# Two heads stacked in an output product, and expert routing weights repeated by DMA from a device scratch

## The chip, the core and the metric

The kernel runs on one core of a Trainium2 chip: TensorE (PE, its weight loads listed as PEld), VectorE (DVE), ScalarE (ACT), GpSimd (POOL) and SyncE (SP), which here only issues DMAs. The metric is the device time of one execution in microseconds; lower is better. Durations below come from one profiled execution of the kernel before.

## The reference

The input x has 4 batches of 256 tokens of width 256. Two layers follow, each an attention and a mixture of experts, each added to x after a layer norm.

- Layer 0 attention: 16 heads of 16, with quantised query and output projections.
- Layer 0 experts: 8 experts of width 256. Every token gets 8 routing weights: `out = einsum('bte,betd->btd', weights, e_out)`, where `e_out` is the down product of `silu(gate) * up`.
- Layer 1 attention ("second attention", latent): 16 heads of 128 with compressed queries (96) and keys and values (64): `out = einsum('bhqk,bkhd->bqhd', attn, v).reshape(...)`, then `out @ W_o`, with `v = kv_c @ W_uv`.
- Layer 1 block: a grouped attention (4 groups of 8 heads), then 32 experts of width 128, of which each token uses 8, and a shared expert of weight one: `act = silu(g) * u; moe = einsum('tei,te,eih->th', act, wfull, Wd)`.

## The kernel before

The program runs five stages one after the other: quantised attention, `experts` of layer 0, `latent_attention`, `grouped_attention`, `experts` of layer 1. Engines are ordered by semaphores written out by hand, and each engine executes its own instruction list in order. Nearly every float32 product is split into a high and a low part and done as three matmuls (`split3`, L76 to L78).

**Experts** (`experts`, L911). The work is cut into units of 128 hidden columns: 16 units in layer 0 (two per expert), 33 in layer 1 (one per expert, and the shared one). A unit's 384 KB of weights come into one of two `stage` buffers by an SP DMA (L995); ACT makes the high half `w_hi` (L1048), POOL the low half `w_lo` (L1022). SP loads unit v+2 when unit v has been split (L993 and L994). The 1024 tokens are taken in two chunks of 512 columns. For chunk n of the running count, PE forms the gate product (L1236) and the up product (L1240) in one PSUM bank each, and then the *weight row*: a bfloat16 matmul (L1247) of a 0/1 selector with the transposed routing weights (three bfloat16 parts, `wT`), which leaves the unit's routing weight for every token on all 128 partitions of a third bank. ACT applies silu (L1078). DVE multiplies up by silu (`gu`, L1185), then the weight row by `gu` (`act_f`, L1188). ACT rounds to `act_hi` (L1080) and DVE subtracts to `act_lo` (L1190). The down product (L1257, twelve 256-column matmuls) accumulates in four banks over all units; PE does it one chunk late, so its order is gate and up of chunk n+1, weight row n+1, down of chunk n.

ACT's order in `run_units` (L1297) matters: both chunks of units in turn, where the split of unit v+1's weights (`refill`, L1048) stands right behind the `act_hi` of unit v's first chunk. The split also waits until the down products of unit v-1 have read the buffer.

Before the units, the routing weights `wfull` are computed on DVE (L1106 to L1162), cut into three bfloat16 parts (L1171 to L1175), transposed by PE (L1271) and copied (L1178). In layer 0 the stage also prepares the latent attention: 12 products (`LatentSetup.product`), the last 8 of which multiply W_uv by W_o for two heads each; ACT copies each twice (L846, L847) and POOL subtracts (L896).

**Latent attention** (L1319). Four batches times four groups of four heads. For each group PE projects the queries (L1587), transposes the probabilities of the group before (L1623), transposes the queries (L1596), attends (L1632), scores the next group (L1609, L1611) and applies the output product (L1642, 24 matmuls of 256 columns). The values have 64 columns, held twice on 128 partitions, as [high, low]; the `c` product of a head has its rows twice in the same way. DVE rotates the queries (L1511 to L1514, operands in SBUF) and takes the maxima; POOL normalises the probabilities (L1441) and adds the rotated halves (L1438).

Loops over groups and units run as hardware loops (`Fori`) on each engine, with the last rounds written out.

Of the kernel before, what the change touches and what calls it, by code (L numbers as in the profile page):

```python
# [14 lines left out]
P = 128  # L15
# [50 lines left out]
def wait_from_one(eng, sem, value):  # L66

    if not isinstance(value, int) or value > 0:
        eng.wait_ge(sem, value)
# [18 lines left out]
def pipelined(eng, outer, inner, begin, step, finish):  # L88

    def within(o, i, renew=False):
        step(Group(o * inner + i, o, i), Group(o * inner + i + 1, o, i + 1), edge=False, renew=renew)

    begin(Group(0, 0, 0))
    with eng.Fori(0, outer - 1) as o:
        with eng.Fori(0, inner - 2) as i:
            within(o, i)
        within(o, inner - 2, renew=True)
        step(Group(o * inner + inner - 1, o, inner - 1), Group(o * inner + inner, o + 1, 0), edge=True, renew=False)  # L100
    last = outer - 1
    with eng.Fori(0, inner - 1) as i:
        within(last, i)
    finish(Group(outer * inner - 1, last, inner - 1))
# [122 lines left out]
def quantised_attention(env, latent):  # L227
# [4 lines left out]
    with ExitStack() as mem:  # L232
# [175 lines left out]
        with ExitStack() as loop:  # L408
# [35 lines left out]
            def _(pool):  # L444
# [19 lines left out]
                with pool.Fori(0, GROUPS - 1) as i:  # L464
                    parts(i + 2)
                    values(i + 1)

            @block.scalar
            def _(act):
# [29 lines left out]
                with act.Fori(0, GROUPS - 1) as i:  # L499
                    group(i + 1)  # L500
# [80 lines left out]
            def _(pe):  # L581
# [10 lines left out]
                def scores(g):  # L592
                    pe.wait_ge(s_Ta, 2 * g.n + 2)
                    pe.wait_ge(s_Tv, g.n + 1)
                    for u in range(4):
# [3 lines left out]
                                      2 * g.n + u // 2 - 1 if not isinstance(g.n, int) or g.n else 0)  # L599
# [111 lines left out]
class LatentSetup:  # L711
# [31 lines left out]
    def keep(self, mem):  # L743
# [7 lines left out]
        self.c_hi, self.c_lo = sb("c_hi", [P, H1, D], F32R), sb("c_lo", [P, H1, D], F32R)  # L751
# [18 lines left out]
    PRODUCTS = 12  # L770
# [4 lines left out]
    def product(self, n):  # L775
# [6 lines left out]
        heads = slice(2 * n - 8, 2 * n - 6)  # L782
        view = lambda v: v.rearrange("p (h d) -> p h d", h=2)
        return view(self.bank(n)[:]), view(self.exact[n % 2][:]), self.c_hi[:, heads, :], self.c_lo[:, heads, :], 1.0
# [17 lines left out]
    def tensor_products(self, pe):  # L802
        for n in range(self.PRODUCTS):
# [4 lines left out]
            if n < 4:  # L808
                for j in range(4):
                    h = 4 * n + j  # L810
                    last = pe.matmul(self.bank(n)[0:QC, j * KVC:(j + 1) * KVC], self.uqT[:, h, :], self.ukT[:, h, :],
                                     start=True, stop=True)
            else:
                for j in range(2):
                    h = 2 * n - 8 + j
                    last = pe.matmul(self.bank(n)[:, j * D:(j + 1) * D], self.uvT2[:, h, :], self.wo[:, h, :],
                                     start=True, stop=True)
# [93 lines left out]
def experts(env, tag, layer, latent=None, out=None):  # L911
# [11 lines left out]
    with ExitStack() as mem:  # L923
# [9 lines left out]
        NS = 8 if layer == 0 else RW  # L933
# [3 lines left out]
        wpart = sb("wpart", [P, NT, 3, RW], BF16)  # L937
        wrest = sb("wrest", [P, NT, RW])
        wT = sb("wT", [3 * RW, TOK], BF16)
# [4 lines left out]
        gu = sb("gate_up", [P, CH])  # L944
# [12 lines left out]
        s_sel, s_out = sem("selector_loaded"), sem("result_stored")  # L957
# [4 lines left out]
        s_wpart, s_wTp, s_wT = sem("w_parts_ready"), sem("wT_in_psum"), sem("wT_ready")  # L962
        s_hi, s_lo = sem("unit_hi_ready"), sem("unit_lo_ready")
        s_gate, s_up, s_wb = sem("gate_in_psum"), sem("up_in_psum"), sem("w_rows_in_psum")
        s_sg, s_gu, s_act = sem("silu_ready"), sem("gate_up_ready"), sem("act_ready")
# [5 lines left out]
        GATE, UP, WB, X7 = env.bank[4:8]  # L971
# [8 lines left out]
        def _(sp):  # L980
# [8 lines left out]
            sp.dma_start(sel[:], dram["sel"][:, 0:NS * P]).then_inc(s_sel, 16)  # L989

            def load(u, j, it):

                sp.wait_ge(s_hi, 2 * it + j + 1)  # L993
                sp.wait_ge(s_lo, 2 * it + j + 1)  # L994
                sp.dma_start(stage[j][:], weights[u]).then_inc(s_stage[j], 16)  # L995

            with sp.Fori(0, (UNITS - 2) // 2) as it:
                for j in range(2):
                    load(2 * it + 2 + j, j, it)
            if UNITS % 2:  # L1000
                load(UNITS - 1, 0, (UNITS - 3) // 2)
# [9 lines left out]
        def _(pool):  # L1011
# [18 lines left out]
            with pool.Fori(0, (UNITS - 2) // 2) as it:  # L1030
# [6 lines left out]
        def _(act):  # L1037
# [17 lines left out]
            norm.scalar_hi(act, [GATE, UP], h_hi)  # L1055
            if latent is not None:
                latent.scalar_keys(act)
            for c in range(NC):
                act.wait_ge(s_lg, c + 1)
                act.activation(logitT[:, c * CH:(c + 1) * CH], [WB, X7][c][0:32, :], ACT.Copy).then_inc(s_lgc, 1)  # L1060
# [7 lines left out]
            else:  # L1068
                act.wait_ge(s_lgt, 1)
                act.activation(score[:], WB[:, 0:NT * 32].rearrange("p (t e) -> p t e", e=32),  # L1070
                               ACT.Sigmoid).then_inc(s_sc, 1)

            def unit(n):
# [3 lines left out]
                wait_from_one(act, s_gu, n)  # L1077
                act.activation(sg[:], GATE[:], ACT.Silu).then_inc(s_sg, 1)  # L1078
# [7 lines left out]
        def _(dve):  # L1086
# [3 lines left out]
            norm.vector_lo(dve, [GATE, UP], h_hi, h_lo)  # L1090
# [15 lines left out]
            if layer == 0:  # L1106
# [6 lines left out]
                dve.tensor_scalar(inh, WB[:, 0:NT * 32].rearrange("p (t e) -> p t e", e=32)[:, :, 0:E],  # L1113
# [31 lines left out]
                link(dve.tensor_tensor(wfull[:, :, 0:E], in_zone_w[:], row(total[:], E), ALU.mult))  # L1145
            else:
# [14 lines left out]
                link(dve.tensor_tensor(wfull[:, :, 0:E], score[:], row(total[:], E), ALU.mult))  # L1161
                link(dve.memset(wfull[:, :, E:E + 1], 1.0))  # L1162

            steps = [0]

            def step(ins):
                steps[0] += 1
                ins.then_inc(s_wpart, 1)
                dve.wait_ge(s_wpart, steps[0])

            step(dve.tensor_copy(wpart[:, :, 0, :], wfull[:]))  # L1171
            step(dve.tensor_tensor(wrest[:], wfull[:], wpart[:, :, 0, :], ALU.subtract))
            step(dve.tensor_copy(wpart[:, :, 1, :], wrest[:]))
            step(dve.tensor_tensor(wfull[:], wrest[:], wpart[:, :, 1, :], ALU.subtract))
            step(dve.tensor_copy(wpart[:, :, 2, :], wfull[:]))  # L1175
            for h in range(2):
                dve.wait_ge(s_wTp, h + 1)
                dve.tensor_copy(wT[:, h * CH:(h + 1) * CH],  # L1178
                                [WB, X7][h][:].bitcast(BF16)[0:3 * RW, 0:CH]).then_inc(s_wT, 1)

            def unit(n):
                n, c = n
                dve.wait_ge(s_up, n + 1)
                dve.wait_ge(s_sg, n + 1)
                dve.tensor_tensor(gu[:], UP[:], sg[:], ALU.mult).then_inc(s_gu, 1)  # L1185
                dve.wait_ge(s_wb, n + 1)
                dve.wait_ge(s_gu, n + 1)
                dve.tensor_tensor(act_f[:], WB[:], gu[:], ALU.mult).then_inc(s_act, 1)  # L1188
# [14 lines left out]
        def _(pe):  # L1203
            if latent is not None:
                latent.tensor_latent(pe)
            norm.tensor_transpose(pe, [GATE, UP])
# [3 lines left out]
            for c in range(NC):  # L1210
                pe.wait_ge(norm.s_lo, 2 * c + 2)
                cols = slice(c * CH, (c + 1) * CH)
                for k in range(KD):
                    last = split3(pe, [WB, X7][c][:], (wr_hi[:, k, :], wr_lo[:, k, :]),
# [3 lines left out]
            for t in range(NT):  # L1218
                last = pe.transpose(WB[:, t * 32:(t + 1) * 32], logitT[:, tokens(t)], env.ident[0:32, 0:32])
# [8 lines left out]
            def gate_up_part(u, c, j, n):  # L1228
# [5 lines left out]
                wait_from_one(pe, s_sg, n)  # L1234
                for k in range(KD):
                    last = split3(pe, GATE[:], (gate_w(w_hi[j], k), gate_w(w_lo[j], k)), h[k], k == 0, k == KD - 1)  # L1236
                last.then_inc(s_gate, 1)
                wait_from_one(pe, s_gu, n)
                for k in range(KD):
                    last = split3(pe, UP[:], (up_w(w_hi[j], k), up_w(w_lo[j], k)), h[k], k == 0, k == KD - 1)  # L1240
                last.then_inc(s_up, 1)

            def weight_rows(c, n, e):

                cols = slice(c * CH, (c + 1) * CH)
# [1025 lines left out]
```

## Time and profile before

| what | value |
|---|---|
| three runs, us | 1531.75, 1531.86, 1533.88 (median 1531.86) |
| span of the profiled execution, first to last instruction | 1529.8 us |
| the profiled execution's own time | not listed; the runs lie 2.0 to 4.1 us above the span |
| mean granted TensorE clock | 0.949 |
| PE busy | 1361.3 us (89%) |
| DVE busy | 1023.1 us (67%) |
| ACT busy | 782.1 us (51%) |
| POOL busy | 478.6 us (31%) |
| instructions | 27029 |
| DMA, mean over the span | 28 GB/s, 42.46 MB |

By stage, about: quantised attention to 226 us, experts of layer 0 to 418, latent attention to 671, grouped attention to 1201, experts of layer 1 to the end. A busy share is a mean over stages with different limits, and a busy PE is not PE at its peak: matmuls are pipelined and their ends are modelled, so the distance between the starts of two matmuls tells more than the duration of one. What an edit is worth is read from the wait that ends last in its stage.

### The profile page before, as it was taken

How to read it: one execution, taken by the hardware profiler on the slowest of the kernel's cores; microseconds unless marked ns; L12 is line 12 of the kernel's file. 1: busy time of each engine (PE TensorE's matmuls, PEld its weight loads, DVE VectorE, ACT ScalarE, POOL GpSimd, SP SyncE). 2: the span in 40 equal slices, each digit the busy share in tenths (PEclk: the TensorE clock that was granted, in tenths of full speed). 3: DMA queues.
4: the chain of work that ended last, by engine and by line, in shares of the span. 5: the costliest groups of instructions: out<-in, count | busy, mean ns of one | idle time of the engine just before them, and what ended most of it. 6: DMA issues, size and time to landing. Idle time of an engine off the chain costs nothing. (4 is left out here: it accounts for less than half of the span.)

```text
span 1529.8 us, 27029 instructions
## 1 busy us (share of the span) xinstructions
PE 1361.3 (89%) x8480; PEld 1151.2 (75%) x8480; DVE 1023.1 (67%) x2085; ACT 782.1 (51%) x2027; POOL 478.6 (31%) x603
## 2 busy tenths in 40 slices
PE   3799957999879999944999999999999689999998
PEld 2577735888658877833988898898889578888887
DVE  7688878544567787765778677777787554444444
ACT  2466626333246666643666576657656533333332
POOL 2311127112124334433334345426433302112111
PEclk8899977999979999986999999999999799999999
DMA  6000001111000000011001000000000201111111
GB/s 266 1 1 0 0 8 44 29 43 41 11 1 1 0 0 0 1 73 63 1 0 36 29 0 34 28 0 0 0 1 0 71 21 41 51 41 41 51 41 38
DMA packets 13281, 42.46 MB, mean 28 GB/s; under 512 B 2246, under 2 KB 3846, under 8 KB 11465
## 3 DMA queue, kind: packets, MB, share of 16 engines
q1 hardware_dynamic: 13228, 41.85, 8.2%
q8 instruction: 22, 0.36, 0.1%
q14 instruction: 31, 0.25, 0.1%
HBM read 40.79 MB, written 1.05 MB: 27 GB/s over the span
## 5 line engine op out<-in xcount | busy, mean ns | idle before, releaser
L1022 POOL TENSOR_TENSOR f_w_lo<-f_stage,f_w_hi 128x768 fp32r<-128x768 f32 x49 | 90.7, 1852 | 351.5 <-ACT f_w_hi L1048 351.5
L1803 POOL TENSOR_TENSOR ga_prob<-ga_prob,ga_rinv 128x128 f32<-128x128 f32 (+1 forms) x256 | 120.3, 508 | 191.0 <-DVE ga_rinv L1954 191.0
L1080 ACT ACTIVATE f_act_hi<-f_act_f 128x512 fp32r<-128x512 f32 x98 | 61.9, 632 | 230.2 <-DVE f_act_f L1188 230.2
L1185 DVE TENSOR_TENSOR f_gate_up<-bank,f_silu_gate 128x512 f32<-128x512 f32 x98 | 67.8, 691 | 145.4 <-PE bank L78 145.4
L76 PE MATMUL bank<-f_h_hi,f_w_hi 128*128 128x512 f32 x392 | 156.4, 399 | 0.0
L77 PE MATMUL bank<-f_h_lo,f_w_hi 128*128 128x512 f32 x392 | 155.1, 396 | 0.0
L78 PE MATMUL bank<-f_h_hi,f_w_lo 128*128 128x512 f32 x392 | 153.9, 393 | 0.0
L76 PE MATMUL bank<-f_w_hi,f_act_hi 128*128 128x256 f32 x392 | 129.0, 329 | 2.6 <-DVE f_act_lo L1190 2.6
L1190 DVE TENSOR_TENSOR f_act_lo<-f_act_f,f_act_hi 128x512 fp32r<-128x512 f32 x98 | 67.9, 693 | 68.4 <-ACT f_act_hi L1080 68.4
L78 PE MATMUL bank<-f_w_hi,f_act_lo 128*128 128x256 f32 x392 | 110.9, 283 | 0.0
L77 PE MATMUL bank<-f_w_lo,f_act_hi 128*128 128x256 f32 x392 | 110.7, 282 | 0.0
L1873 ACT ACTIVATE ga_prob<-bank,ga_nmax 128x128 f32<-128x128 f32 (+1 forms) x256 | 103.4, 443 | 0.0
L1441 POOL TENSOR_TENSOR la_prob<-la_prob,la_rinv 128x512 f32<-128x512 f32 x64 | 64.7, 1043 | 113.5 <-DVE la_rinv L1526 113.5
L1919 DVE TENSOR_TENSOR ga_pT_lo<-bank,ga_pT_hi 128x384 fp32r<-128x384 f32 x128 | 63.9, 551 | 45.2 <-ACT ga_pT_hi L1852 45.0
L76 PE MATMUL bank<-ga_T_hi 128*128 128x256 f32 x256 | 93.3, 364 | 0.2 <-DVE ga_T_lo L1947 0.2
L1078 ACT ACTIVATE f_silu_gate<-bank 128x512 f32<-128x512 f32 x98 | 58.7, 599 | 57.4 <-PE bank L78 57.3
L78 PEld LDWEIGHTS bank<-f_h_hi,f_w_lo 128*128 128x128 f32 x392 | 74.5, 190 | 16.5
L76 PE MATMUL bank<-ga_w_hi,ga_hs_hi 128*128 128x512 f32 (+1 forms) x192 | 76.4, 398 | 10.8 <-ACT ga_qkv L1848 7.3
L76 PEld LDWEIGHTS bank<-f_h_hi,f_w_hi 128*128 128x128 f32 x392 | 75.1, 192 | 13.7 <-issue 0.3
L1960 DVE TENSOR_REDUCE ga_nmax<-bank 128x1 f32<-128x128 f32 (+1 forms) x256 | 78.3, 351 | 10.2 <-PE bank L2097 10.2
L77 PEld LDWEIGHTS bank<-f_h_lo,f_w_hi 128*128 128x128 f32 x392 | 75.2, 192 | 12.1
L76 PEld LDWEIGHTS bank<-f_w_hi,f_act_hi 128*128 128x128 f32 x392 | 75.7, 193 | 3.0 <-DVE f_act_lo L1190 3.0
(367 smaller groups left out, 4394.6 us busy)
## 6 DMA issues: line engine op xcount, KB each, us to landing
f_stage<-in_f_weights SPq DMA_DIRECT2D x49, 384.0 KB, 3.1
ga_stage_w<-in_ga_w SPq DMA_DIRECT2D x4, 1280.0 KB, 5.6
ga_stage_wo<-in_ga_wo SPq DMA_DIRECT2D x4, 1024.0 KB, 5.0
la_wo<-in_la_wo SPq DMA_DIRECT2D x1, 2048.0 KB, 15.7
x<-in_x SPq DMA_DIRECT2D x1, 1024.0 KB, 4.9
la_ctxT<-in_ctxT SPq DMA_DIRECT2D x1, 1024.0 KB, 6.8
qa_mask<-in_mask SPq DMA_DIRECT2D x1, 1024.0 KB, 10.5
la_uvT<-in_uvT SPq DMA_DIRECT2D x1, 1024.0 KB, 11.3
```

The costliest lines, as they stand in the source:

```text
L76: pe.matmul(out, ah, bh, start=start, stop=False, skip_group_check=True)
L77: pe.matmul(out, ah, bl, start=False, stop=False, skip_group_check=True)
L78: return pe.matmul(out, al, bh, start=False, stop=stop, skip_group_check=True)
L1022: pool.tensor_tensor(w_lo[j][:], stage[j][:], w_hi[j][:].bitcast(F32), ALU.subtract).then_inc(s_lo, 1)
L1080: act.activation(act_hi[c][:], act_f[:], ACT.Copy).then_inc(s_ahi, 1)
L1185: dve.tensor_tensor(gu[:], UP[:], sg[:], ALU.mult).then_inc(s_gu, 1)
L1190: dve.tensor_tensor(act_lo[c][:], act_f[:], act_hi[c][:].bitcast(F32), ALU.subtract).then_inc(s_alo, 1)
L1441: pool.tensor_tensor(prob[:, u], prob[:, u], rinv[:, u, :].unsqueeze(2).broadcast_to([P, 2, S]), ALU.mult).then_inc(s_prob, 1)
L1803: pool.tensor_tensor(prob[:, h, cols], prob[:, h, cols], rinv[:, h, t:t + 1].broadcast_to([P, cols.stop - cols.start]), ALU.mult).then_inc ...
L1873: act.activation(prob[:, h, cols], bank[4 + h % 4][:, t * S:t * S + (t + 1) * P], ACT.Exp, bias=nmax[:, h, t:t + 1], accum_out=rsum[:, h, ...
L1919: dve.tensor_tensor(pT_lo[:, h, :], TURNED[h][:, 0:S + P], pT_hi[:, h, :].bitcast(F32), ALU.subtract).then_inc(s_pTl, 1)
L1960: dve.tensor_reduce(nmax[:, h, t:t + 1], bank[4 + h % 4][:, t * S:t * S + (t + 1) * P], AX_X, ALU.max, negate=True).then_inc(s_max, 1)
```

## The change

Three things change.

1. **Weight rows.** The selector, the bfloat16 parts and the matmul per chunk go. `wfull` is transposed in float32 and copied to `wT` [33, 1024]; SP stores it to a scratch tensor in device memory and, for each expert, loads one 4 KB row onto 128 partitions (`wb`, two buffers of 512 KB). DVE multiplies the row by silu (`sgw`), then up by that. In SP's list `load_rows` stands behind `load`. Gate and up get two PSUM banks each.
2. **Output product.** The two heads of a pair stand on partitions 0 to 63 and 64 to 127: `c` is held once per pair (8 products instead of 12 in layer 0), and the output product takes 12 matmuls for a group instead of 24. For that ACT copies the low-part rows of the attention output, DVE adds them to the high-part rows (four 64x256 additions), ACT rounds the sum and POOL subtracts.
3. **Loops.** Every `Fori` becomes a Python loop, written out in full.

```diff
     begin(Group(0, 0, 0))
-    with eng.Fori(0, outer - 1) as o:
...
+    for n in range(outer * inner - 1):
+        cur, nxt = Group(n, n // inner, n % inner), Group(n + 1, (n + 1) // inner, (n + 1) % inner)
+        step(cur, nxt, edge=nxt.inner == 0, renew=cur.inner == inner - 2 and cur.outer < outer - 1)
...
-    PRODUCTS = 12
+    PRODUCTS = 8
...
+                for j in range(4):
+                    h = 4 * n - 16 + j
+                    last = pe.matmul(self.bank(n)[:, j // 2 * D:(j // 2 + 1) * D], self.uvT2[:, h, :], self.wo[:, h, :],
+                                     start=j % 2 == 0, stop=j % 2 == 1)
...
-        sel = sb("sel", [3 * RW, NS * P], BF16)
+        wT = sb("wT", [RW, TOK])
+        w_dram = nc.dram_tensor(f"{tag}_w_rows", (RW, TOK), F32, kind="Internal").ap()
+        wb = [sb(f"wb{j}", [P, TOK]) for j in range(2)]
...
-        GATE, UP, WB, X7 = env.bank[4:8]
+        GATE, UP = env.bank[4:8:2], env.bank[5:8:2]
+        FREE = [GATE[1], UP[1]]
+        PER = 2 if layer == 0 else 1
+        ROWS = UNITS // PER
...
+            def load(u):
+
+                sp.wait_ge(s_hi, u - 1)
+                sp.wait_ge(s_lo, u - 1)
+                sp.dma_start(stage[u % 2][:], weights[u]).then_inc(s_stage[u % 2], 16)
+
+            def load_rows(r):
+
+                if r >= 2:
+                    sp.wait_ge(s_act, NC * PER * (r - 1))
+                sp.dma_start(wb[r % 2][:], w_dram[r:r + 1, :].broadcast_to([P, TOK])).then_inc(s_wbl[r % 2], 16)
+
+            for u in (2, 3):
+                load(u)
+            sp.wait_ge(s_wT, 2)
+            sp.dma_start(w_dram, wT[:]).then_inc(s_wd, 16)
+            sp.wait_ge(s_wd, 16)
+            for r in range(2):
+                load_rows(r)
+            for u in range(UNITS):
+                if u + 4 < UNITS:
+                    load(u + 4)
+                if u % PER == PER - 1 and u // PER + 2 < ROWS:
+                    load_rows(u // PER + 2)
...
-            step(dve.tensor_copy(wpart[:, :, 0, :], wfull[:]))
...
+                dve.tensor_copy(wT[:, h * CH:(h + 1) * CH], FREE[h][0:RW, :]).then_inc(s_wT, 1)
...
+                r = n // (NC * PER)
+                dve.wait_ge(s_wbl[r % 2], 16 * (r // 2) + 16)
+                dve.wait_ge(s_sg, n + 1)
+                dve.tensor_tensor(sgw[:], wb[r % 2][:, c * CH:(c + 1) * CH], sg[:], ALU.mult).then_inc(s_sgw, 1)
                 dve.wait_ge(s_up, n + 1)
-                dve.tensor_tensor(gu[:], UP[:], sg[:], ALU.mult).then_inc(s_gu, 1)
-                dve.wait_ge(s_wb, n + 1)
-                dve.tensor_tensor(act_f[:], WB[:], gu[:], ALU.mult).then_inc(s_act, 1)
+                dve.wait_ge(s_sgw, n + 1)
+                dve.tensor_tensor(act_f[:], UP[c][:], sgw[:], ALU.mult).then_inc(s_act, 1)
...
-            def weight_rows(c, n, e):
-                pe.matmul(WB[:], sel[:, bass.ds(e * P, P)], wT[:, cols], start=True, stop=True).then_inc(s_wb, 1)
...
+            def outputs_low(n):
+                for p in range(2):
+                    pool.wait_ge(s_oh, 2 * n + p + 1)
+                    pool.tensor_tensor(oT_lo[:, p], oT[:, p], oT_hi[:, p].bitcast(F32), ALU.subtract).then_inc(s_ol, 1)
...
+            for n in range(0, B * NG - 1):
+                rope_sum(n + 1)
+                outputs_low(n)
+                normalise(n + 1)
...
+                    act.activation(o_low[KVC:, p], bank[6 + p][KVC:, :], ACT.Copy).then_inc(s_olow, 1)
+                for p in range(2):
+                    act.wait_ge(s_oT, 4 * n + 2 * p + 2)
+                    act.activation(oT_hi[:, p], oT[:, p], ACT.Copy).then_inc(s_oh, 1)
...
+                    for j in range(2):
+                        cols = slice(j * S, (j + 1) * S)
+                        dve.tensor_tensor(oT[j * KVC:(j + 1) * KVC, p], bank[6 + p][0:KVC, cols], o_low[KVC:, p, cols],
+                                          ALU.add).then_inc(s_oT, 1)
...
-                    for h in range(HG):
-                        last = split3(pe, Y[:, t * D:(t + 1) * D], (oT_hi[:, h, tokens(t)], oT_lo[:, h, tokens(t)]),
+                    for p in range(2):
+                        last = split3(pe, Y[:, t * D:(t + 1) * D], (oT_hi[:, p, tokens(t)], oT_lo[:, p, tokens(t)]),
...
```

## Rows read from the trace of the kernel before

**Rows 1.** Windows view, two stretches: length, busy time (count) per engine, granted clock, DMA share, GB/s.

```profile
465.00:671.00 206.00, 189.31 (x1348) 164.57 (x1345) 156.95 (x334) 130.14 (x367) 78.19 (x84) 1.00 0.00 0
...
1240.00:1520.00 280.00, 280.00 (x1585) 235.57 (x1584) 131.52 (x190) 101.44 (x159) 57.16 (x31) 1.00 0.14 41
```

**Rows 2.** Timeline, PE around one weight-row matmul (L1247), layer 1: start, us, engine, line, operation.

```profile
1299.64 0.39 PE L78 MATMUL bank<-f_h_hi,f_w_lo 128*128 128x512 f32 x1
...
1299.87 0.39 PE L1247 MATMUL bank<-f_wT,f_sel 99*128 99x512 bf16 x1
...
1300.22 0.28 PE L77 MATMUL bank<-f_w_lo,f_act_hi 128*128 128x256 f32 x1
...
1308.69 0.39 PE L1247 MATMUL bank<-f_wT,f_sel 99*128 99x512 bf16 x1
```

**Rows 3.** Waits of SyncE's DMA queue: total us, times, longest us.

```profile
SPq L994 <- POOL f_w_lo L1022: 412.6, 45, 47.1
```

**Rows 4.** Timeline, layer 1, steady units: POOL, SP, DVE and ACT legs of one unit.

```profile
1298.70 1.84 POOL L1022 TENSOR_TENSOR f_w_lo<-f_stage,f_w_hi 128x768 fp32r<-128x768 f32 x1 [6.99 <-ACT f_w_hi L1048]
...
1300.77 0.33 SPq L995 DMA_DIRECT2D f_stage<-in_f_weights  x1
...
1304.48 0.69 DVE L1185 TENSOR_TENSOR f_gate_up<-bank,f_silu_gate 128x512 f32<-128x512 f32 x1 [1.42 <-PE bank L78]
...
1305.27 0.69 DVE L1188 TENSOR_TENSOR f_act_f<-bank,f_gate_up 128x512 f32<-128x512 f32 x1
...
1306.00 0.63 ACT L1080 ACTIVATE f_act_hi<-f_act_f 128x512 fp32r<-128x512 f32 x1 [2.28 <-DVE f_act_f L1188]
...
1306.54 0.83 ACT L1048 ACTIVATE f_w_hi<-f_stage 128x768 fp32r<-128x768 f32 x1
...
1307.53 1.84 POOL L1022 TENSOR_TENSOR f_w_lo<-f_stage,f_w_hi 128x768 fp32r<-128x768 f32 x1 [6.97 <-ACT f_w_hi L1048]
```

**Rows 5.** DMA issues: out<-in, engine, operation, count, KB each, median us from issue to landing.

```profile
f_stage<-in_f_weights SPq DMA_DIRECT2D x49, 384.0 KB, 3.1
...
ga_stage_wo<-in_ga_wo SPq DMA_DIRECT2D x4, 1024.0 KB, 5.0
...
out<-x SPq DMA_DIRECT2D x4, 256.0 KB, 2.5
...
f_wr<-in_f_wr SPq DMA_DIRECT2D x2, 128.0 KB, 1.9
```

**Rows 6.** Timeline, starts of the expert stages: routing weights, transposes, first down matmuls (layers 1, 0).

```profile
1228.83 0.42 DVE L1161 TENSOR_TENSOR f_wfull<-f_score,f_total 128x256 f32<-128x256 f32 x1
...
1231.38 1.09 PE L1271 MATMUL bank<-ident_bf,f_wpart 128*99 128x128 bf16 x8 [4.19 <-DVE f_wpart L1175]
...
1238.12 0.47 PE L76 MATMUL bank<-f_w_hi,f_act_hi 128*128 128x256 f32 x1
...
276.42 0.47 PE L76 MATMUL bank<-f_w_hi,f_act_hi 128*128 128x256 f32 x1
```

**Rows 7.** Windows view at layer 1's start; source view of L896 (ns min/median/max).

```profile
1233.00:1235.00 2.00, 2.00 (x5) 1.62 (x6) 1.23 (x2) 0.63 (x1) 0.00 (x0) 0.50 0.00 0
...
L896 POOL TENSOR_TENSOR la_c_lo<-la_exact,la_c_hi x8: 1259/1264/1500, 256.4 to 265.7; 128x512 fp32r<-128x512 f32 x8
```

**Rows 8.** Timeline, latent attention, one group: projection, rotation, attend, output, normalisation.

```profile
561.44 0.40 PE L76 MATMUL bank<-la_wa_hi,la_qs_hi 96*128 x1
...
562.97 0.42 DVE L1511 TENSOR_TENSOR la_rot_a<-la_q,la_key_cos 128x256 f32<-128x256 f32 x1 [0.64 <-ACT la_q L1453]
...
567.02 0.47 PE L1632 MATMUL bank<-la_pT_hi,la_vs 128*128 128x512 f32 x1 [0.43 <-DVE la_pT_lo L1540]
...
572.71 0.36 PE L76 MATMUL bank<-la_c_hi,la_oT_hi 128*128 x1
...
572.88 4.04 POOL L1441 TENSOR_TENSOR la_prob<-la_prob,la_rinv 128x512 f32<-128x512 f32 x4 [6.99 <-DVE la_rinv L1526]
```

**Rows 9.** Source view of L1512: ns min/median/max, first and last start.

```profile
L1512 DVE TENSOR_TENSOR la_rot_b<-la_q,la_key_sin x32: 284/810/1122, 434.8 to 649.1; 128x128 f32<-128x128 f32 x32
```

More of the change, by code:

```diff
@@ L66, in wait_from_one @@
 def wait_from_one(eng, sem, value):
-    if not isinstance(value, int) or value > 0:
+    if value > 0:
         eng.wait_ge(sem, value)
@@ L88, in pipelined @@
 def pipelined(eng, outer, inner, begin, step, finish):
-    def within(o, i, renew=False):
-        step(Group(o * inner + i, o, i), Group(o * inner + i + 1, o, i + 1), edge=False, renew=renew)
     begin(Group(0, 0, 0))
-    with eng.Fori(0, outer - 1) as o:
[L97 to L104, printed above, removed]
+    for n in range(outer * inner - 1):
+        cur, nxt = Group(n, n // inner, n % inner), Group(n + 1, (n + 1) // inner, (n + 1) % inner)
+        step(cur, nxt, edge=nxt.inner == 0, renew=cur.inner == inner - 2 and cur.outer < outer - 1)
+    finish(Group(outer * inner - 1, outer - 1, inner - 1))
 class Norm:
@@ L463, in _ @@
                 parts(1)
-                with pool.Fori(0, GROUPS - 1) as i:
+                for i in range(0, GROUPS - 1):
                     parts(i + 2)
@@ L498, in _ @@
                 group(0)
-                with act.Fori(0, GROUPS - 1) as i:
+                for i in range(0, GROUPS - 1):
                     group(i + 1)
@@ L955, in experts @@
             best = sb("best", [P, NT, 8])
-        s_sel, s_out = sem("selector_loaded"), sem("result_stored")
+        s_out = sem("result_stored")
+        s_wd, s_wbl = sem("w_rows_stored"), [sem(f"w_rows_loaded{j}") for j in range(2)]
         s_const, s_wr, s_stage = sem("const_loaded"), sem("wr_split"), [sem(f"stage_loaded{j}") for j in range(2)]
@@ L1029, in _ @@
                 latent.gpsimd_products(pool)
-            with pool.Fori(0, (UNITS - 2) // 2) as it:
+            for it in range(0, (UNITS - 2) // 2):
                 for j in range(2):
@@ L1059, in _ @@
                 act.wait_ge(s_lg, c + 1)
-                act.activation(logitT[:, c * CH:(c + 1) * CH], [WB, X7][c][0:32, :], ACT.Copy).then_inc(s_lgc, 1)
+                act.activation(logitT[:, c * CH:(c + 1) * CH], FREE[c][0:32, :], ACT.Copy).then_inc(s_lgc, 1)
             if layer == 0:
@@ L1076, in unit @@
                 act.wait_ge(s_gate, n + 1)
-                wait_from_one(act, s_gu, n)
-                act.activation(sg[:], GATE[:], ACT.Silu).then_inc(s_sg, 1)
+                wait_from_one(act, s_sgw, n)
+                act.activation(sg[:], GATE[c][:], ACT.Silu).then_inc(s_sg, 1)
                 act.wait_ge(s_act, n + 1)
@@ L1300, in run_units @@
     unit((0, 0))
-    with eng.Fori(0, loops) as it:
+    for it in range(0, loops):
         for j in range(2):
@@ L1434, in _, with rope_sum @@
         def _(pool):
-            def group(n):
+            def rope_sum(n):
                 for t in range(2):
@@ L1574, in finish @@
                 pT_low(last.n)
-                outputs_low(last.n)
+                outputs_summed(last.n)
                 residual(last.n, last.outer)
@@ L1784, in _ @@
         def _(sp):
-            with sp.Fori(0, NKV - 1) as g:
+            for g in range(0, NKV - 1):
                 sp.wait_ge(s_whi, NCH * g + NCH)
```

143 lines of the change are left out of this document (47 added, 96 removed).

## The prediction

> **What bounds the kernel now.** I read the windows first, since the share of the whole span mixes five stages. In the experts of layer 1 and in the latent attention [rows 1] PE is busy for 280.00 of 280 us and 189.31 of 206 us, and the granted clock is 1.00: both stages run at the pace of PE's own list, and a matmul taken out of either is a gain, so long as nothing else becomes late. Next, the timeline around one weight-row matmul [rows 2]: it starts 0.23 us after the matmul before it, and 0.35 us lie between its start and that of the second down product. One down product of 256 columns takes 0.117 us (that is the spacing inside a run of them), so the weight row costs PE 0.35 - 0.117 = 0.23 us. From one unit to the next 1308.69 - 1299.87 = 8.82 us pass; without its two weight rows a unit would be 8.82 - 0.47 = 8.36 us. Over 98 chunks this is 22.8 us, the gain if PE stays the bound.
>
> Third, the queue of SP, because the weight rows move there. SP waits for POOL's `w_lo` 45 times, 412.6 us in all [rows 3]: its loads are not free to run ahead, each is tied to the end of a split. That costs nothing now, since the transfer then has a whole unit to land in. The question is what is put behind it.
>
> **Weight rows, layer 1: a loop closes.** In the new list `load(u+4)` waits until unit u+2 is split, and `load_rows(u+2)` stands behind it. So the row of unit v is issued only when `w_lo` of the same unit v is done, with a 384 KB load ahead of it. That split stands on ACT behind the `act_hi` of the first chunk of unit v-1, which now needs the row of unit v-1. The legs of the circle [rows 4]: DVE's first product to its second 1305.27 - 1304.48 = 0.79 us; to `act_hi` 0.73; to `w_hi` 0.54; to `w_lo` 0.99; `w_lo` itself 1.84; its end (1298.70 + 1.84 = 1300.54) to SP's issue 0.23. Together 5.12 us. Then the load and the row must land, and the next `sgw` starts.
>
> The price of that landing is not in the trace, so I bound it [rows 5]. The row alone (128 x 4 KB = 512 KB) lies between 384 KB at 3.1 us and 1024 KB at 5.0: 3.1 + 128/640 x 1.9 = 3.5. Low end: the load ahead costs the row nothing, so that 3.5 plus one more issue of about 0.3 stands, and it could even be 3.1, as for 384 KB. High end: one after the other, 3.1 + 3.5 = 6.6. I take both as one transfer of 896 KB, 3.1 + 512/640 x 1.9 = 4.6 us, because the two large rows show that more bytes cost much less than a second fixed time. The circle is then 5.12 + 4.6 = 9.75 us, above both 8.36 and the present 8.82. The rows become the bound of the stage: 28 steps x (9.75 - 8.82) = +26. In the other five units the row is there in time (two are loaded ahead), at 5 x -0.47 = -2.3.
>
> The Trainium skill, "DMA: Bandwidth & Descriptors", section "Anatomy of one DMA — SWDGE (gpsimd) path", gives about 2.0 us fixed plus bytes at 436 GB/s, fitted there for DMAs that GpSimd issues. By that 896 KB would land in some 4.1 us, an estimate by that page, the circle would be 9.2 us and the sum about 14 us smaller, still slower than before. No run so far shows which of the two holds for a row that 128 partitions read from the same place.
>
> **Start of layer 1.** The five steps of splitting the weights into bfloat16 parts lie between 1228.83 and 1231.38 [rows 6] and go: 2 us sooner. In their place stand a store of 132 KB (about 1.9 us, by the 128 KB row of [rows 5]; 2.5 by the 256 KB one) and a row of 3.5 us, with a copy and two issues, before the first `sgw`. The first down product, now at 1238.12, comes at about 1240.5. PE has only a chunk of products in hand then. At 1233 to 1235 the clock granted is 0.50 (1.2 GHz) and five matmuls take 2 us [rows 7]; a new wait keeps it there for longer. I take +4 us, bounds 0 and +7. Sum of layer 1: +26 - 2.3 + 4 = **+27.5**.
>
> **Layer 0.** There a row serves two units, and is asked for a unit ahead: from the split of the unit before to the first chunk that needs it some 8 us are spare, against 4.6 of landing. PE remains the bound: 30 chunks x -0.233 = -7. POOL's eight subtractions of 1.26 us [rows 7] become four and the stage could start about 5 us sooner, but the store and the row stand on the same path, and its first down product at 276.42 [rows 6] moves little; with the clock, +4. Sum **-3**, bounds -12 and +3.
>
> **Latent attention.** Twelve 256-column matmuls go from each group, 12 x 0.117 = 1.40 us, 16 x 1.40 = 22 us if PE alone counted. One group [rows 8]: projection 561.44, rotation on DVE 562.97 (+1.53), attend 567.02, output product 572.71, 24 x 0.117 = 2.81 us long, so the next projection starts at 575.52 and the period is 14.08 us. POOL's last normalisation ends at 572.88 + 4.04 = 576.92, now 1.40 us after that start, and before the rotation wants to begin. With the output product shorter the projection starts 2.80 us ahead of POOL's end, and the rotation meets POOL. That such meetings cost shows in the rotation's second multiply, two SBUF operands [rows 9]: 284 ns at best, 810 ns in the median. So I let the rotation wait until POOL is through: it starts 2.80 us after the projection instead of 1.53, and 1.27 of the 1.40 us are lost. Left are 0.13 x 15 = **-2**; if the wait does not come, -1.2 to -1.4 a group, -18 to -21.
>
> The Trainium skill, "SBUF — State Buffer", section "Who interferes with whom", says that a DVE instruction with two SBUF inputs and a GpSimd instruction that reads SBUF exclude each other for the length of the earlier one. By that rule the gain is the -2, without it the -18; the median against the minimum in [rows 9] agrees with the rule.
>
> The new steps there are two copies of the low rows on ACT, four additions on DVE, two roundings on ACT and two subtractions on POOL instead of two on each of ACT and DVE. They lie between attend and output, beside PE's scores of the next group (attend to output is 5.69 us, [rows 8]), and POOL does its two ahead of normalising. I cost them at nothing; were that cover gone, some 2 us a group by my estimate (a 512-column DVE step is 0.69 us [rows 4]), 30 in all.
>
> **Loops.** Written-out code against hardware loops: the matmul spacing shows no gap at a loop's end, so 0, bounds -3 and +3. Nothing else moves.
>
> **Sum.** +27.5 - 3 - 2 = +22.5. The profiled execution's span is 1529.8 us, and the runs lie 2.0 to 4.1 us above it (its own time is not listed); the changed span would be about 1552. On the median of the runs, 1531.86 + 22.5 = **1554 us**.
>
> **Rivals.**
>
> *A, the other side: rows in time.* The circle decides from 8.36 us, a landing of 3.25 us: up to there, with the row's bytes costing the load behind almost nothing, PE stays the bound. For it: 3.1 us for 384 KB is already close. Against it: the row stands behind a load and has more bytes than it. Layer 1 would give 32 x -0.47 + 4 = -11, layer 0 -3, latent attention -2: 1516, or 1500 with the whole latent gain. Break-even of the steady part is a landing of 3.7 us.
>
> *B, late rows, and the latent attention gets its -18.* The collision of [rows 9] would then be hidden or the rotation fitted in between POOL's operations. The blocked median speaks against it. 1554 - 16 = 1538.
>
> *C, rows far later.* 128 reads of one 4 KB line may be slower than a plain load; no row shows it. With 6.6 us of landing the circle is 11.7 us, 28 x 2.9 = +81 and the time about 1610; with PE idle for a fifth of each unit the clock may fall as well. From 11 us a unit on I count it here, 1590 and up.
>
> *D, the change does not act:* the rows arrive so that the loss and the gains cancel, within 3 us of the time before.
>
> **How the numbers follow.** The forecast (late rows, 9.0 to 11 us a unit, latent attention near 0) has 0.55: the circle is read from the code and five of its legs from rows, only the landing is open. B has 0.12, C 0.12, A 0.18, D 0.03. B gives a slower kernel at most landings. So faster by over 0.2% is A, 0.18; slower is the forecast, B and C, 0.78 after a little for ends that meet zero; between, 0.04. (0.2%, 3 us, is about what a measurement of this kernel can tell from no change.) The range leaves out most of C and the better half of A: 1522 to 1590; the forecast's own is 1534 to 1590 (9.0 to 11 us a unit).
>
> **What would show it.** In layer 1, weight-row matmuls gone, 8.36 us of PE work in a unit of 9.2 to 11 us, DVE waiting at `sgw` for SP's row, and the row issued right behind the load after `w_lo`. A landing under 3.3 us and PE at 280 of 280 would prove A. In latent attention a period near 13.9 us with the second rotation multiply longer than 810 ns in the median; 12.7 us would prove B. In layer 0, chunks of 4.18 us without waits. What would make me wrong first is the landing time: each 1 us of it is 28 us of the sum.

## The result, and the profile after

The changed kernel takes **1545.5 us** (median of four runs, 1542.4 to 1547.8) against 1531.95 for the kernel before (four runs): ratio 1.0082, 95% interval 1.0069 to 1.0096, or 13.5 us slower. The profiled execution's span is 1543.6 us.

First the windows of the changed kernel in the two stages, latent attention and layer 1's experts (columns as in [rows 1]; the first stretch is as long as that of [rows 1] and 3 us earlier, as the stage is).

```profile
462.00:668.00 206.00, 175.34 (x1162) 146.16 (x1162) 171.31 (x364) 142.00 (x394) 100.92 (x113) 0.98 0.00 1
1240.00:1520.00 280.00, 262.36 (x1407) 216.50 (x1407) 154.79 (x175) 86.73 (x145) 53.90 (x30) 0.99 0.28 98
```

PE has become idle in both: 262.36 of 280 us in the experts, 175.34 of 206 in the latent attention, where the twelve matmuls taken out of each group have become waiting time rather than a shorter group. The waits of layer 1 (engine, line, what it waited for: total us, times, longest) name the new bound, and the DMA issues give its landing:

```profile
DVE f_silu_weighted L1180 <- DMA f_wb<-f_w_rows: 66.0, 30, 6.0
```

```profile
f_wb<-f_w_rows SPq DMA_DIRECT2D x41, 512.0 KB, 4.1
f_stage<-in_f_weights SPq DMA_DIRECT2D x49, 384.0 KB, 3.1
```

DVE waits for the row 30 times, 66 us, once at the start of the stage and then in 29 turns of the circle. The timeline of one turn of the circle answers to [rows 4]:

```profile
1314.12 0.69 DVE L1180 TENSOR_TENSOR f_silu_weighted<-f_wb,f_silu_gate 128x512 f32<-128x512 f32 x1 [4.67 <-DMA f_wb<-f_w_rows]
1314.92 0.69 DVE L1183 TENSOR_TENSOR f_act_f<-bank,f_silu_weighted 128x512 f32<-128x512 f32 x1
1315.64 0.63 ACT L1087 ACTIVATE f_act_hi<-f_act_f 128x512 fp32r<-128x512 f32 x1 [6.43 <-DVE f_act_f L1183]
1316.18 0.83 ACT L1055 ACTIVATE f_w_hi<-f_stage 128x768 fp32r<-128x768 f32 x1
...
1317.08 1.82 POOL L1029 TENSOR_TENSOR f_w_lo<-f_stage,f_w_hi 128x768 fp32r<-128x768 f32 x1 [10.36 <-ACT f_w_hi L1055]
1317.59 1.86 DVE L1180 TENSOR_TENSOR f_silu_weighted<-f_wb,f_silu_gate 128x512 f32<-128x512 f32 x1 [0.59 <-ACT f_silu_gate L1085]
1318.98 0.33 SPq L989 DMA_DIRECT2D f_stage<-in_f_weights  x1
1319.35 0.43 SPq L995 DMA_DIRECT2D f_wb<-f_w_rows  x1
...
1323.62 0.69 DVE L1180 TENSOR_TENSOR f_silu_weighted<-f_wb,f_silu_gate 128x512 f32<-128x512 f32 x1 [1.98 <-DMA f_wb<-f_w_rows]
```

Each step releases the next: product, `act_f`, `act_hi`, split on ACT, split on POOL, load, row, and the next product 1323.62 - 1314.12 = 9.50 us later. Over the 29 turns that end in such a wait the median is 9.36 us: 0.80 + 0.73 + 0.54 + 0.91 + 1.84 + 0.07 + 0.38 for the legs, in that order, and 4.10 from the row's issue to the product (medians of the starts and ends in the timeline, leg by leg).

The first product of the stage and the first of its last unit stand here for the kernel before, then for the changed one:

```profile
1232.85 0.68 DVE L1185 TENSOR_TENSOR f_gate_up<-bank,f_silu_gate 128x512 f32<-128x512 f32 x1
...
1516.32 0.69 DVE L1185 TENSOR_TENSOR f_gate_up<-bank,f_silu_gate 128x512 f32<-128x512 f32 x1 [1.53 <-PE bank L78]
```

```profile
1227.33 0.69 DVE L1180 TENSOR_TENSOR f_silu_weighted<-f_wb,f_silu_gate 128x512 f32<-128x512 f32 x1 [5.99 <-DMA f_wb<-f_w_rows]
...
1530.59 0.69 DVE L1180 TENSOR_TENSOR f_silu_weighted<-f_wb,f_silu_gate 128x512 f32<-128x512 f32 x1 [0.71 <-ACT f_silu_gate L1085]
```

The 32 units between them took 283.5 us before and 303.3 after. The routing weights, whose last multiply starts at 1228.83 before [rows 6] and 1218.9 after, are 4.0 and 8.4 us ahead of the first product. So layer 1 loses 19.8 + 4.4 us and wins 0.5 at the end: +23.7. It starts 9.9 us earlier than before, though: 3.2 us are won by the end of layer 0 (first projection at 429.59 against 432.79), almost nothing in the latent attention as a whole (239.0 us in both, from that projection to the first instruction of the grouped attention: 2.2 are won between its first and its last rotation, and 2.1 are lost behind the last one), and 6.7 from there to the routing weights, where the change has nothing but written-out loops. (The 4.6 us in the expectation of `e3_loops_only` below were counted from the last rotation.)

### The profile page after: what moved, and what is told of

Same layout as the page of the kernel before. It is cut to its first block and busy times, and to the rows that moved or that the text cites. A ratio compares the mean times of both kernels' runs of the same rounds, so it can differ in the third digit from the quotient of the medians.

```text
span 1543.6 us, 22500 instructions
## 1 busy us (share of the span) xinstructions
PE 1341.8 (87%) x8188; PEld 1129.7 (73%) x8190; DVE 1079.1 (70%) x2107; ACT 786.3 (51%) x2051; POOL 498.1 (32%) x631
## 5 line engine op out<-in xcount | busy, mean ns | idle before, releaser
L1180 DVE TENSOR_TENSOR f_silu_weighted<-f_wb,f_silu_gate 128x512 f32<-128x512 f32 x98 | 110.5, 1128 | 132.6 <-DMA f_wb<-f_w_rows 72.1
L76 PE MATMUL bank<-f_h_hi,f_w_hi 128*128 128x512 f32 x392 | 161.3, 411 | 7.8 <-POOL f_w_lo L1029 6.0
L78 PE MATMUL bank<-f_h_hi,f_w_lo 128*128 128x512 f32 x392 | 157.0, 401 | 0.0
L76 PE MATMUL bank<-f_w_hi,f_act_hi 128*128 128x256 f32 x392 | 115.2, 294 | 22.6 <-DVE f_act_lo L1185 22.0
L77 PEld LDWEIGHTS bank<-f_w_lo,f_act_hi 128*128 128x128 f32 x392 | 76.1, 194 | 1.8
L78 PEld LDWEIGHTS bank<-f_w_hi,f_act_lo 128*128 128x128 f32 x392 | 76.2, 194 | 0.0
```

What stands on the lines that cost most here:

```text
L76: pe.matmul(out, ah, bh, start=start, stop=False, skip_group_check=True)
L77: pe.matmul(out, ah, bl, start=False, stop=False, skip_group_check=True)
L78: return pe.matmul(out, al, bh, start=False, stop=stop, skip_group_check=True)
L1180: dve.tensor_tensor(sgw[:], wb[r % 2][:, c * CH:(c + 1) * CH], sg[:], ALU.mult).then_inc(s_sgw, 1)
```

## Experiments

### The circle in SP's queue

**Row ahead of the load, as early as its buffer allows** (`e1_row_first`):

```diff
-                if u + 4 < UNITS:
-                    load(u + 4)
                 if u % PER == PER - 1 and u // PER + 2 < ROWS:
                     load_rows(u // PER + 2)
+                if u + 4 < UNITS:
+                    load(u + 4)
```

> The changed kernel, with one swap in SP's list: the row of unit u+2 is asked for ahead of the load of unit u+4, so as soon as the products of unit u have freed its buffer. Theory (the circle load, row, first chunk, split is what costs, and nothing of the row's 512 KB itself): a row then has some 12 us to land in, PE is the bound of layer 1's experts at 8.36 us a unit, its 32 steps take 268 us instead of 304, and the time is 1545 - 36 = 1509 us (1504 to 1514). Rival (the bytes are the cost: 512 KB more per unit slow the weight loads, or VectorE's product with the row, blocked for up to 1.9 us by GpSimd's subtraction, sets the pace): units stay at 9 us or more, the time above 1530.

Measured: 1515.7 us, 0.9881 of the kernel before (0.9866 to 0.9895), 30 us less than the changed kernel. Its windows view, its waits and two starts of units:

```profile
1240.00:1460.00 220.00, 220.00 (x1247) 192.41 (x1246) 122.07 (x155) 85.84 (x130) 47.98 (x26) 1.00 0.34 106
```

```profile
DVE f_silu_weighted L1180 <- DMA f_wb<-f_w_rows: 6.1, 1, 6.1
```

```profile
1410.78 0.69 DVE L1180 TENSOR_TENSOR f_silu_weighted<-f_wb,f_silu_gate 128x512 f32<-128x512 f32 x1 [0.78 <-ACT f_silu_gate L1085]
1415.02 1.27 DVE L1180 TENSOR_TENSOR f_silu_weighted<-f_wb,f_silu_gate 128x512 f32<-128x512 f32 x1 [1.37 <-ACT f_silu_gate L1085]
1419.26 0.69 DVE L1180 TENSOR_TENSOR f_silu_weighted<-f_wb,f_silu_gate 128x512 f32<-128x512 f32 x1 [0.78 <-ACT f_silu_gate L1085]
```

PE is busy throughout again, and of 30 waits for a row one is left, at the start. The same bytes move, at a higher rate (106 GB/s). So the loss lay in the place of the row in SP's list, not in its 512 KB; the rival falls. The time is 2 us above the end of my interval: a unit at PE's own pace is 8.48 us here (1419.26 - 1410.78), not 8.36, since the gate and up products lie 0.234 us apart and not 0.229 as in the kernel before.

**Row behind its own split, but ahead of the load** (`e2_row_then_load`):

```diff
-                if u + 4 < UNITS:
+                if layer == 0 and u + 4 < UNITS:
                     load(u + 4)
+                if layer and u + 4 < UNITS:
+                    sp.wait_ge(s_lo, u + 3)
                 if u % PER == PER - 1 and u // PER + 2 < ROWS:
                     load_rows(u // PER + 2)
+                if layer and u + 4 < UNITS:
+                    load(u + 4)
```

> The changed kernel, layer 1: the row still waits until its own unit is split, but goes ahead of the load instead of behind it. The other legs of the circle are 4.89 us with the issue. Theory (what makes the row late is the load ahead of it): the row alone lands in about 3.5 us, the circle is 8.4 us, near PE's own 8.36, and the time is near 1510. Rival (128 partitions that read one 4 KB row are slow by themselves, and the 4.1 us from issue to landing stay): 4.89 + 4.1 = 9.0 us a unit, 0.4 less than the median of 9.36, and about 1530.

Measured in a single run: 1531.5 us; the median unit is 8.77 us. Issue to landing, in the middle of the stage, and then for the last row of the changed kernel (issued at 1521.07), which has no other transfer of the program beside it:

```profile
f_wb<-f_w_rows SPq DMA_DIRECT2D x20, 512.0 KB, 3.9
f_stage<-in_f_weights SPq DMA_DIRECT2D x20, 384.0 KB, 4.5
```

```profile
f_wb<-f_w_rows SPq DMA_DIRECT2D x1, 512.0 KB, 3.4
```

The unit lies between the theory's 8.4 and the rival's 9.0, the time at the rival's. But the rival's cause does not follow: the row is not alone here either, since the load is issued 0.41 us behind it, and that load now needs 4.5 us instead of 3.1. Seven rows of these kernels had no other transfer of the program beside them; they landed in 3.3 to 3.9 us, 3.38 in the median, which is what I had interpolated from plain loads (3.5). So a row read by 128 partitions is not slow by itself: alone it needs 3.4 us, ahead of a load 3.9 and behind one 4.1. The load ahead costs the circle 0.6 us more than the load behind (9.36 - 8.77): the later issue, 0.38, and 0.2 of landing.

### The latent attention

**Rotation reads PSUM** (`e4_rot_psum`, from the changed kernel; all three multiplies alike):

```diff
+                    qp = bank[t][:].rearrange("p (h f) -> p h f", h=HG)
-                    dve.tensor_tensor(rot_a[:, t], q[:, t, :, KVC:], cs(key_cos, 0, RD), ALU.mult).then_inc(s_rot, 1)
+                    dve.tensor_tensor(rot_a[:, t], qp[:, :, KVC:], cs(key_cos, 0, RD), ALU.mult).then_inc(s_rot, 1)
...
```

> The changed kernel, latent attention: VectorE's three rotation multiplies read the queries from PSUM instead of from their copy in SBUF, so that each has one SBUF operand; nothing else is moved. In the changed kernel the turned queries start 4.33 to 4.81 us after the projection, before 3.34. Theory A (two SBUF operands are blocked by GpSimd's normalisation, and this alone eats the shorter output product): they return to about 3.4 us, a group takes 12.8 us instead of 13.93, and 15 groups give 17 us: 1528. Rival B (GpSimd's own order: the sum of the rotated halves stands behind its normalisation, which ends 3.0 us after the projection): the turned queries still come at 3.9 or later, and at most 6 us are gained: 1539 or more.

Measured: 1521.0 us, 0.992 (0.9908 to 0.9933), 24.5 us less than the changed kernel. One rotation of the changed kernel, then one with the PSUM operand:

```profile
542.99 1.04 POOL L1415 TENSOR_TENSOR la_prob<-la_prob,la_rinv 128x512 f32<-128x512 f32 x1
543.14 1.17 DVE L1497 TENSOR_TENSOR la_rot_a<-la_q,la_key_cos 128x256 f32<-128x256 f32 x1
...
544.80 0.84 POOL L1410 TENSOR_TENSOR la_q<-la_rot_a,la_rot_b 128x256 f32<-128x256 f32 x1 [0.77 <-DVE la_rot_b L1500]
544.98 0.81 DVE L1498 TENSOR_TENSOR la_rot_b<-la_q,la_key_sin 128x128 f32<-128x128 f32 x1
545.69 0.42 PEld L1586 LDWEIGHTS bank<-ident,la_q 128*128 128x128 f32 x4 [1.18 <-POOL la_q L1410]
```

```profile
545.40 0.41 DVE L1498 TENSOR_TENSOR la_rot_a<-bank,la_key_cos 128x256 f32<-128x256 f32 x1
545.74 0.28 DVE L1499 TENSOR_TENSOR la_rot_b<-bank,la_key_sin 128x128 f32<-128x128 f32 x1
545.93 0.28 DVE L1501 TENSOR_TENSOR la_rot_b<-bank,la_key_sin 128x128 f32<-128x128 f32 x1
```

In the changed kernel the multiply of 0.41 us takes 1.17, ending 0.3 us behind POOL's normalisation beside it (542.99 + 1.04 = 544.03), and the next half's 0.81 (0.28 at best) beside POOL's sum; PE's weight load waits 1.18 us for that sum. With one SBUF operand the three take 0.41, 0.28 and 0.28, and they start at the same distance from the projection as before the edit (1.66 to 2.26 us in the steady groups), so the edit has changed their length and not their start. The turned queries start 3.58 to 3.93 us after the projection (4.33 to 4.81 in most groups before the edit), the period is 12.3 to 12.9. Theory A holds, and Rival B has a remainder: they don't reach 3.4, because POOL's sum still stands behind its normalisation (2.80 us after the projection, 0.3 after the rotation of that half is done). The Trainium skill, "SBUF — State Buffer", section "Who interferes with whom", says that such a pair of instructions excludes each other for the whole of the earlier one; the 1.17 against 0.41 us agree.

**The same operand in the kernel before** (`e6_before_rot_psum`, the same diff on the old kernel):

> The kernel before, with nothing changed but the rotation's operand (PSUM instead of the SBUF copy). With this operand the changed kernel took 1.63 us less per group than the kernel before, more than the 1.41 us of the twelve matmuls. Theory (the rotation was blocked in the kernel before too, 810 ns against 284 in its second multiply, and PE waited some tenths of a us for it in each group): attend moves from 5.58 to about 5.15 us after the projection, the period from 14.17 to about 13.75, the time to 1533 - 6 = 1527. Rival (the old order hid the block, and the extra came from the new steps): within 1.5 us of 1533.

Measured: 1520.3 us, 0.9914 (0.9899 to 0.9928), 12.5 us less than the 1532.7 of the kernel before in the runs beside it. Two projections in a row with attend between them, and the projection that ends the group of [rows 8] in the kernel before:

```profile
473.78 0.40 PE L76 MATMUL bank<-la_wa_hi,la_qs_hi 96*128 96x512 f32 x1
...
478.80 0.48 PE L1633 MATMUL bank<-la_pT_hi,la_vs 128*128 128x512 f32 x1 [0.41 <-DVE la_pT_lo L1541]
...
487.39 0.40 PE L76 MATMUL bank<-la_wa_hi,la_qs_hi 96*128 96x512 f32 x1
```

```profile
575.60 0.40 PE L76 MATMUL bank<-la_wa_hi,la_qs_hi 96*128 x1
```

The period is 13.61 us instead of 14.17, attend starts 5.02 us after the projection instead of 5.58. The direction was right and the size twice what I had expected: 15 x 0.56 = 8.4 us, and 3.5 more in the second group (14.63 against 18.11). So the block had cost the kernel before some 12 us, out of sight as long as one only asked what PE does; the prediction's reading that the latent attention runs at the pace of PE's own list was not right.

**The stack without the rows** (`e7_stack_no_rows`: the kernel before with written-out loops, plus the second part of the change, parts as in the diff above):

> The kernel before with its loops written out (1524.9 us) and the stacked output product, but with the weight rows still made by a matmul. Theory (the output product's twelve matmuls are eaten by the blocked rotation, as a group of 13.93 us against 14.17 says): -4 us in the latent attention and about -1 in layer 0's preparation, 1520 (1517 to 1523). Rival (the small gain there came with the rows, and the stack alone gives its twelve matmuls, 16 x 1.41 us): 1503.

Measured: 1523.9 us, 0.9935 (0.992 to 0.995), just above the expected interval and 1.0 below the kernel with written-out loops alone, an amount that these runs cannot tell from zero. With `e8_stack_rot_no_rows` (the same with the PSUM operand) the four corners are there: the operand alone -12 us, the stack alone -1, both 1524.9 - 1496.5 = **-28**. So the stack is worth some 16 us once the rotation is out of POOL's way, and next to nothing before that. The operand's own corner was run with hardware loops and the other three with written-out ones; the 16 us suppose that the operand's gain and the loops' add.

### The loops

**Loops written out and nothing else** (`e3_loops_only`):

```diff
-    with eng.Fori(0, outer - 1) as o:
...
+    for n in range(outer * inner - 1):
...
```

> The kernel before with nothing changed but its hardware loops, all written out. The changed kernel gained 4.6 us between the end of the latent attention and the start of layer 1's experts, where no instruction of the change lies. Theory (the loops cost something in the grouped attention): that stage is about 5 us shorter, the other stages within 1 us, the time 1527. Rival (the loops are free, as I predicted, and the 5 us come from the stages around it): no change, 1532 within 1.5.

Measured: 1524.9 us, 0.9949 (0.9936 to 0.9961): 8.4 us less than the 1533.3 of the kernel before in the runs beside it. ACT in the grouped attention at the first round behind a turn of the outer loop, in the kernel before, with the instruction packets that were fetched in its gap (queue and kind: packets, MB, share of the DMA engines), and then with written-out loops:

```profile
853.45 1.98 ACT L1841 ACTIVATE ga_wo_hi<-ga_stage_wo 128x2048 fp32r<-128x2048 f32 x1
857.53 0.87 ACT L1848 ACTIVATE ga_qkv<-bank 128x256 f32<-128x256 f32 x2 [2.10 <-issue]
...
q14 instruction: 1, 0.01, 1.1%
```

```profile
851.09 1.98 ACT L1833 ACTIVATE ga_wo_hi<-ga_stage_wo 128x2048 fp32r<-128x2048 f32 x1
852.90 0.93 ACT L1840 ACTIVATE ga_qkv<-bank 128x256 f32<-128x256 f32 x2
```

ACT stands still for 2.10 us with nothing to wait for that the profile shows ("issue"), and PE waits for it. That round takes 34.13 us with the loop and 32.06 without, the same one loop turn later (a gap of 1.95 us) 34.02 and 32.06; other rounds differ by up to 0.09. One 8 KB packet of instructions is fetched in either gap, and in both gaps of `e6_before_rot_psum`, which has the loops too; without the loops ACT has no such gap. That ACT waits for these instructions is likely, but no view says which engine a packet is for. The grouped attention gains 5.1 us (first to last product with `ga_T_hi`: 462.9 against 457.8), the latent attention about 2, between its first two groups. Layer 1 is 1.1 us shorter, but in `e6_before_rot_psum`, with its loops, it is 1.0 shorter too, so that is not the loops'; and the latent attention starts 2.3 us later than in the kernel before, an amount by which profiles of kernels with the same instructions differ up to there. The theory holds for the grouped attention; that the other stages stay within 1 us does not.

### Both edits, and matmul rows against DMA rows

`e5_both` is the changed kernel with the edits of `e1_row_first` and `e4_rot_psum`.

> The changed kernel with both edits at once: the rows asked for ahead of the load, and the rotation reading PSUM. Theory (they act in different stages and add): 1545.5 - 30 - 24.5 = 1491 us (1487 to 1495), units of 8.48 us and groups of 12.5. Rival (the gain of one is partly that of the other, for instance through the clock): above 1497.

Measured: **1490.4 us**, 0.9726 (0.9712 to 0.974), 42 us below the kernel before. In layer 1:

```profile
1240.00:1460.00 220.00, 220.00 (x1263) 193.61 (x1262) 124.52 (x158) 87.45 (x132) 48.06 (x26) 1.00 0.35 110
```

PE is the bound there again, and the two gains add.

> The same with the rotation reading PSUM: against the kernel with both edits it differs only in where the weight rows come from (a matmul here, an early DMA there). Theory (a DMA row in time saves 0.35 us a unit in 48 units, 17 us, and costs about 4 us at the start of either expert stage): 1491 + 17 - 8 = 1500 (1495 to 1505). Rival (the DMA rows, even in time, give nothing): 1491 or less.

Measured: 1496.5 us, 0.9766 (0.9752 to 0.978). The DMA rows are worth 6.1 us when they come in time, not the 9 that I had worked out: layer 1's 32 units gain 283.75 - 269.01 = 14.7 us and layer 0's 4.0, but both stages start later, layer 1 by 4.3 us (routing weights to first product 8.3 us against 4.0), layer 0 by more (first product at 277.4 against 267.4; the 272.6 of `e7_stack_no_rows`, with the same instructions up to there, shows how far that number moves by itself).

## Why the prediction was right, and where it was not

**Layer 1, +27.5 forecast, +23.7 measured.** The circle is there with the legs in the order of the forecast. Forecast 9.75, measured 9.36 in the median: the legs without the landing were 4.89, not 5.12 (from the end of `w_lo` to SP's issue it is 0.07, not 0.23, and ACT's split to POOL's 0.91, not 0.99), and load and row together landed 0.38 + 4.10 = 4.48 us after the load's issue, where I took 4.6. The Trainium skill's "DMA: Bandwidth & Descriptors", section "Anatomy of one DMA — SWDGE (gpsimd) path", would give 4.1 for their 896 KB, an estimate by that page; the measurement lies between. Against that, a few turns of 10.0 to 12.2 us lift the mean of the 29 turns to 9.63. The start was forecast at +4 and is +4.4.

**The weight row's price** was right, but part of it comes back. With both edits a unit of layer 1 takes 8.39 us, so (8.83 - 8.39)/2 = 0.22 us a row, against my 0.23. In layer 0 of the changed kernel, and in both stages of the row-first one, it is 8.48: there 24 gate and up products a unit lie 0.234 us apart instead of 0.229, 0.1 us a unit that I had not in the sum. What slows them is open.

**Layer 0, -3 forecast, -3.2 measured**, with the parts off: the units took 3.5 us less, not 7, and the start cost 0.4, not 4. That the sum came out is partly luck: `e2_row_then_load` and `e4_rot_psum` have the same instructions up to the first projection, which comes at 432.55 and 429.79 there, 0.2 and 3.0 us ahead of the kernel before.

**Latent attention, -2 forecast, -0.1 measured for the whole stage**, -2.2 from the first to the last rotation (214.32 against 212.16 us) and +2.1 behind it. The stretch from the last rotation to the grouped attention, and PE's wait for the last output product, before and after:

```profile
648.74:671.83 23.09, 18.17 (x130) 15.53 (x128) 14.72 (x28) 11.18 (x31) 5.61 (x6) 1.00 0.00 0
667.45 0.39 PE L76 MATMUL bank<-la_c_hi,la_oT_hi 128*128 128x256 f32 x1 [1.41 <-DVE la_oT_lo L1546]
```

```profile
643.37:668.57 25.20, 18.07 (x100) 14.30 (x98) 15.57 (x33) 12.36 (x33) 8.52 (x10) 0.86 0.00 1
664.36 0.58 PE L76 MATMUL bank<-la_c_hi,la_oT_hi 128*128 128x256 f32 x1 [2.83 <-POOL la_oT_lo L1421]
```

The new steps, costed at nothing, are covered in the groups that have scores of a next group beside them; in the last group PE waits 2.83 us for them instead of 1.41, and its output product then runs at a granted clock of 0.50 (1.2 GHz, 664.4 to 667). The clock was not in this term of the sum. The collision with POOL was the right mechanism, as the operand alone shows. Its course was a little different: the rotation is not held until POOL is through with all four normalisations. It starts 1.66 to 2.25 us after the projection, its first multiply is stretched to the end of the operation that is under way, and a later one meets POOL's own sum. And the runs say more than I claimed: the block was there before the change, worth 12 us. The -2.2 is about what the loops alone gave this stretch (2.0); the stack's own part is the -1.0 of its run, about zero. So the size of this term was met for another reason than the forecast's.

**The loops, 0 (±3) forecast, -8.4 measured.** This is the step that failed: "the matmul spacing shows no gap at a loop's end". It shows next to none at an inner loop's end (0.09 us a round); I had not read ACT behind a turn of the outer loop, where "issue" has 2 us at a time, nor the latent attention's second group (18.11 us with the loops, 16.53 without). It is the main reason why the sum was 22.5 and the result 13.5: by stage, layer 0 -3.2, latent attention -0.1, from there to layer 1's routing weights -6.7 and layer 1 +23.7 make, within rounding, the 13.8 us between the spans of the two profiles. By runs, rows +21.6 (1545.5 against 1523.9 without them), stack -1.0 and loops -8.4 make +12.2 on the 1533.3 of the kernel before in those runs.

**Rivals.** Rival A's condition, rows in time, is what the row-first kernel sets up, and its 1515.7 us stand beside A's 1516; that they are so near is partly chance, as it also has the 8.4 us of the loops. With the row asked for in time the change as a whole is a gain. Rival B's missing block is what the PSUM operand produced, and it is worth more than the 16 us that I gave it. Rival C did not come: a row by itself lands in about the time of a plain load of its size (3.38 us, interpolated 3.5). That DVE's new product with two SBUF operands would itself be held up by POOL's `w_lo` (1.86 us at 1317.59 above) I had overlooked; it falls on the second chunk, outside the circle.

## What to carry to other kernels

Before a transfer is put into a queue, write down what its issue waits for and whether that wait depends, through any engine, on the transfer before it: a row that needs only a free buffer was made part of a circle of 9.4 us by standing behind a load that needs something else, and one swap of two lines was worth 30 us. Where PE's work is shortened, look for the engine pair that sets the start of the next group first; here one operand read from PSUM instead of SBUF turned the same twelve matmuls from about 1 us into some 16. And price a loop by the round behind each of its turns on every engine, not by PE's spacing inside it.

## What the runs showed that I had not expected

- A single turn of an outer hardware loop held ACT for 2.10 us without a releaser, with one packet of instructions fetched meanwhile; writing the loops out gave 8.4 us in all.
- Some rows land late: that issued at 1307.17 took 6.9 us instead of 4.1, and those at 1385.05 and 1461.77 5.4 each. In these three windows instruction packets were fetched too, but also beside four other rows, which landed in 3.9 to 4.5 us, and the 5.0 us of the row at 1509.86 came without. The cause stays open.
- In one group of the changed kernel, of 15.76 us, the granted clock fell to half (1.2 GHz) behind PE's wait for the turned queries, and attend took 3.5 us instead of 2.1; in the group of [rows 8] PE was as idle ahead of attend (1.30 of 2.20 us busy from 564.8 to 567) and the clock stayed at 1.00. The other two runs of the stack with the blocked rotation and DMA rows, and the one without the rows, have one or two such groups each (a mean clock of 0.89 over the group); from the third group on none of the runs with the PSUM operand or without the stack has one. So part of what the block costs comes by way of the clock; what decides in which group it falls stays open. The two windows of the changed kernel:

```profile
545.60:547.90 2.30, 1.31 (x8) 0.84 (x9) 2.30 (x6) 0.96 (x2) 0.76 (x2) 1.00 0.00 0
547.90:551.30 3.40, 3.37 (x9) 2.65 (x10) 2.51 (x5) 0.82 (x2) 0.00 (x0) 0.54 0.03 7
```
